# An RK4 scan on one core: `pre` computed in two halves, each with its own semaphore

## The diff under test

`pre` is computed by two VectorE instructions of 32 columns instead of one of 64, each with a semaphore of its own. The closing of the first half waits for the first, that of the second half for its product and then for the second.

```diff
-tl_ready, a_ready, pre_ready, coupled = sems("tl_ready"), sem("a_ready"), sem("pre_ready"), sems("coupled")
+tl_ready, a_ready, pre_ready, coupled = sems("tl_ready"), sem("a_ready"), sems("pre_ready"), sems("coupled")
...
-                dve.scalar_tensor_tensor(pre, a_ps, LAST_CUBE if k == K - 1 else -H * G_TIMES[k] / 3.0, on, ALU.mult,
-                                         ALU.add).then_inc(pre_ready, 1)
+                for h in range(2):
+                    dve.scalar_tensor_tensor(half(pre, h), half(a_ps, h), LAST_CUBE if k == K - 1 else -H * G_TIMES[k] / 3.0,
+                                             half(on, h), ALU.mult, ALU.add).then_inc(pre_ready[h], 1)
...
             def close_large(n, k, h):
                 if h == 0:
-                    dve.wait_ge(pre_ready, n + 1)
-                dve.wait_ge(coupled[h], n + 1)
+                    dve.wait_ge(pre_ready[0], n + 1)
+                    dve.wait_ge(coupled[0], n + 1)
+                else:
+                    dve.wait_ge(coupled[1], n + 1)
+                    dve.wait_ge(pre_ready[1], n + 1)
```

## The computation

```python
def derivative(q, p, drive, coupling, bias):
    dq = q - q ** 3 / 3.0 - p + drive + jnp.tanh(q) @ coupling.T + bias
    dp = EPSILON * (q + ALPHA - BETA * p)          # 0.08, 0.7, 0.8
    return dq, dp

def rk4_step(q, p, drive, coupling, bias):         # DT = 0.01
    dq1, dp1 = derivative(q, p, ...)
    dq2, dp2 = derivative(q + 0.5 * DT * dq1, p + 0.5 * DT * dp1, ...)
    dq3, dp3 = derivative(q + 0.5 * DT * dq2, p + 0.5 * DT * dp2, ...)
    dq4, dp4 = derivative(q + DT * dq3, p + DT * dp3, ...)
    q = clip(q + DT / 6.0 * (dq1 + 2 * dq2 + 2 * dq3 + dq4), -20, 20)
    p = clip(p + DT / 6.0 * (dp1 + 2 * dp2 + 2 * dp3 + dp4), -20, 20)
    return q, p
# x + trace of q over the 256 steps; q and p start at cond (16 x 512)
```

## Where the time went without the edit

| | before |
|---|---|
| median of 3 runs | 1607.56 us |
| the profiled execution: time, span | 1607.27 us, 1605.2 us |
| granted TensorE clock, mean | 1.0 of full speed |
| VectorE (DVE) busy | 1421.0 us, 89% |
| ScalarE (ACT) busy | 1099.9 us, 69% |
| TensorE matmul (PE) busy | 1197.8 us, 75% |
| GpSimd (POOL) busy | 1025.1 us, 64% |
| chain that ended last | VectorE 66%, ScalarE 22%, issue 11% |
| pre, line 483 | 768 at a mean of 218 ns and 256 at 224 ns |

### Profiler output for the unedited kernel

One profiled execution on the slowest core, in us unless ns is written; L12 is line 12 of the kernel. 1 busy time (PEld: TensorE's weight loads), 2 busy tenths in 40 slices (PEclk: granted clock), 3 DMA queues, 4 the chain that ended last, 5 costly groups with the idle time before them and its releaser, 6 DMA issues.

```text
span 1605.2 us, 93243 instructions
## 1 busy us (share of the span) xinstructions
PE 1197.8 (75%) x33045; PEld 1032.6 (64%) x33045; DVE 1421.0 (89%) x11685; ACT 1099.9 (69%) x7553; POOL 1025.1 (64%) x3331
## 2 busy tenths in 40 slices
PE   3777777777777777777777777777777777777776
PEld 3666666666666666666666666666666666666665
DVE  7888998888888989888888888888898988888987
ACT  3677667776667776676766676667777666767675
POOL 2666666666666666666666666666666666666664
DMA  1000000000000000000000000000000000000000
GB/s 48 4 17 17 17 9 12 17 17 17 17 4 17 17 17 17 9 12 17 17 17 17 4 17 17 17 17 5 16 17 17 17 17 4 17 17 17 10 5 15
DMA packets 9741, 23.82 MB, mean 15 GB/s; under 512 B 548, under 2 KB 552, under 8 KB 9272
## 3 DMA queue, kind: packets, MB, share of 16 engines
q1 hardware_dynamic: 9272, 17.86, 4.2%
HBM read 9.47 MB, written 8.39 MB: 11 GB/s over the span
## 4 chain that ended last, share of the span: by engine, by line
DVE 66%; ACT 22%; issue 11%; DMA 0%; PE 0%; DVEq 0%; POOL 0%
ACT t_hilo L302 15%; DVE rough L493 15%; DVE t_hilo L460 13%; DVE pre L483 12%; DVE tf_ps L475 5%; ACT tf_ps L305 4%; DVE q_all L455 4%; DVE r_new L487 3%; DVE q_raw L501 3%; DVE tf_ps L473 3%; DVE y_nat L510 2%; DVE t_lo_top L460 2%; DVE q_ps L501 2%; ACT hd L290 1%; ACT q_m L297 0%
## 5 line engine op out<-in xcount | busy, mean ns | idle before, releaser
L242 PE MATMUL g_ps<-t_hilo,w_lo 128*128 128x16 f16 x12288 | 550.3, 175 | 177.4 <-ACT t_hilo L302 162.1
L302 ACT ACTIVATE t_hilo<-rough 128x32 f16<-128x32 f32 x2048 | 374.8, 227 | 395.3 <-DVE rough L493 363.1
L242 PEld LDWEIGHTS g_ps<-t_hilo,w_lo 128*128 128x128 f16 x12288 | 449.7, 105 | 256.3 <-ACT t_hilo L302 249.1
L247 PE MATMUL g_ps<-t_hilo,w_hi 128*128 128x32 f16 x12288 | 505.6, 189 | 0.0
L247 PEld LDWEIGHTS g_ps<-t_hilo,w_hi 128*128 128x128 f16 x12288 | 409.3, 105 | 8.1
L242 PE MATMUL g_ps_odd<-t_hilo,w_lo 128*128 128x16 f16 x4096 | 251.8, 177 | 206.0 <-ACT t_hilo L302 199.1
L460 DVE CUSTOM_DVE_ANT_1 t_hilo<-tf_ps,t_hilo 128x32 f16<-128x32 f32 x2048 | 307.4, 188 | 99.6 <-ACT tf_ps L305 34.3
L242 PEld LDWEIGHTS g_ps_odd<-t_hilo,w_lo 128*128 128x128 f16 x4096 | 188.8, 106 | 282.7 <-ACT t_hilo L302 282.7
L403 POOL TENSOR_SCALAR r<-r_new,r_bounds 128x64 f32<-128x64 f32 x255 | 100.2, 393 | 301.8 <-DVE r_new L487 301.8
L493 DVE SCALAR_TENSOR_TENSOR rough<-g_ps,pre 128x32 f32<-128x32 f32 x1536 | 254.4, 188 | 11.7 <-issue 1.8
L305 ACT ACTIVATE tf_ps<-q_ps 128x32 f32<-128x32 f32 x1536 | 209.8, 180 | 1.0 <-DVE q_ps L501 0.8
(11 more groups left out here) (81 smaller groups left out, 2283.2 us busy)
## 6 DMA issues: line engine op xcount, KB each, us to landing
x_nat<-in_x SPq DMA_DIRECT2D x32, 256.0 KB
out<-y_nat SPq DMA_DIRECT2D x32, 256.0 KB
c_nat<-in_L_cond_coupling SPq DMA_DIRECT2D x1, 1024.0 KB, 5.4
cond_nat<-in_cond SPq DMA_DIRECT2D x1, 32.0 KB, 5.2
bias_nat<-in_L_cond_bias SPq DMA_DIRECT2D x1, 2.0 KB
```

Source lines behind the costliest of these rows:

```text
L242: return pe.matmul(g_ps(n, j // HJ)[:, j % HJ, 1, :], w_lo[:, k, j * P:(j + 1) * P], t_hilo[n % 2][:, k, 0, :], start=(j % HJ == 0 and k = ...
L247: return pe.matmul(g_ps(n, j // HJ)[:, j % HJ, :, :], w_hi[:, k, j * P:(j + 1) * P], t_hilo[n % 2][:, k, :, :], start=False, stop=(k == J ...
L302: act.activation(t_hi(n, h), half(rough, h), ACT.Tanh, scale=one_over_s).then_inc(th_ready[h], 1)
```

## On the chip

The kernel now needs 1.2% more time.

| | before | after |
|---|---|---|
| median | 1607.63 us (4 runs) | 1626.85 us (4 runs) |
| the profiled span | 1605.2 us | 1624.6 us |
| VectorE busy | 1421.0 us | 1470.9 us |
| one step, median start to start | 6089 ns | 6154 ns |

The ratio is 1.0119 (95% interval 1.0102 to 1.0137): the change makes the kernel 19.2 us slower.

A forecast was written before the change was run, and what follows sets the result against it. VectorE's issue order and dependencies, together with TensorE's large matmuls, were taken to bound the stages. +0.075 - 0.03 = about +0.045 us a step, times 256, is 11 us: 1618 us, range 1605 to 1629.

The forecast's parts named there:

- Stage 2 costs, because `base` already fills the gap behind `pre`.: Stage 2: two halves cost 0.22 us instead of 0.13; all that follows moves by 0.07 to 0.08 us.
- Stages 1 and 3 gain and lose nothing, because the product ends last.: Stages 1 and 3: first rough 0.03 us earlier, second held by the last large matmul's end; nothing gained.
- Stage 0 gains 30 ns, because the second half of `pre` is ready in time.: Stage 0: first rough 0.23 us after pre instead of 0.26, second pre ended in time; gain 0.03 us.
- the second `rough`'s extra wait costs little: At the second rough: its added wait costs little, since pre waits twice already and starts 0.04 us after cubic's end.
- The precedent that the prediction leaned on: At pre: it waits twice already and starts 0.04 us after cubic's end, so an extra wait costs little.
- The sum.: Over one step: +0.075 - 0.03 = about +0.045 us, times 256 is 11 us.
- The way to the other side: Stages 1 and 3 hang on pre too, gaining 0.03 us each: about -4 us, 1604 us; faster by over 0.2%: 0.11.

## Looking back

### Why the prediction was right in direction and too low in size

The kernel took 1626.85 us where 1618 was forecast, with a range of 1605 to 1629: the loss was 19.2 us, not about 11. The main cause of the loss is stage 2 of each step, where VectorE issues back to back ahead of the two `rough` instructions that close the stage: with `pre` in halves there alone the kernel took 10.7 us more. The second is stage 0: halves there alone took 6.3 us more, because the second half of `pre` ends late and is waited for in a separate wait instruction.

The times in ns below are medians over regular steps, counted from the start of the `clip_q` instruction that opens a step.

- **Stage 2 costs, because `base` already fills the gap behind `pre`.** Right in mechanism, and shown. The size was too high for this stage: 75 ns were forecast and 42 measured. The two halves take 195 ns of issue and not 220, since each starts 97 to 98 ns after the one ahead and not 110. The first `rough` came 63 ns later against the stage before. The second came only 33 later: before, it started 24 ns behind the product's semaphore and so hung on the product; now the product had ended when it was due. q came 42 later. It now follows the first `rough`'s result by 34 ns, where it had 22 ns to spare before.
- **Stages 1 and 3 gain and lose nothing, because the product ends last.** Right, and shown: with halves in these two alone the median step stayed at 6089 ns, and the kernel took 1.8 us more, out of irregular steps. A detail was wrong. The first `rough` there doesn't come 30 ns earlier either: it starts 66 ns after a separate wait on the product's first half is over (in stage 1, 2465 and 2531 ns before, 2466 and 2532 with halves in these two stages alone).
- **Stage 0 gains 30 ns, because the second half of `pre` is ready in time.** This step failed, and with it the sentence that the second `rough`'s extra wait costs little. Stage 0 lost 18 ns. The first `rough` did gain 33 ns. But in the full change the second half of `pre` ends at 1108 ns, the separate wait on it is over at 1147, and the second `rough` starts at 1213: 105 ns from end to start. Where the wait belongs to the instruction, as at the first `rough`, the same way takes 34 ns (1011 to 1045). The precedent that the prediction leaned on, `pre` with its two waits at 40 ns behind the cubic, misled: there the late wait is the one declared first, so it belongs to the instruction. With nothing but the order of the two waits exchanged, and halves in stage 0 alone, the kernel took 1604.86 us against 1614.38, and 1608.04 before the change on that chip. So the stage can gain, as the prediction had it, but 23 ns and only with the other order.
- **The sum.** Forecast: +75 - 30 = +45 ns a step. Measured: +42 + 18 + 5 = +65 ns, 16.6 us. A term was missing besides: irregular steps, those more than 60 ns above the median, lie 2.8 us further above it in total than before. That stage 2 was over-sized by 33 ns hid most of the 48 ns that stage 0 was off, so the forecast's nearness to the measured time is in part luck.
- **The way to the other side**, that stages 1 and 3 hang on `pre` and gain 30 ns each, would have made the kernel with halves in these two faster by 15 us. It took 1.8 us more, so this way fell.

The Trainium skill's page Perfetto Trace Analysis, section Identifying Dependency Chains, says that an instruction that waits on multiple engines may have EventSemaphore instructions put ahead of it for the additional conditions. The traces agree: each second `rough` of after, which waits on TensorE and on VectorE, has such a record (1147 ns in stage 0). They also show one where both waits are on VectorE's own results: ahead of `pre` in stage 0, at 682 ns before. The same page, section Per-instruction lifecycle, has an engine's instruction wait in a queue after the sequencer has decoded and pushed it, while a sequencer-only instruction waits in the sequencer ahead of the next one's decoding. That fits the 66 ns behind every separate wait that ended last, and the 34 ns of a wait in the instruction. No run here shows the two parts of the sequencer's time apart.

The irregular steps add 12.5 us before and 15.3 us after. Number VectorE's records in program order, with its separate waits and accumulator reads, and take every 128th: nearly all of these steps hold one, and their delay begins there. It is so for 54 of 55 before the change, 67 of 67 after, 58 of 59 with halves in stage 0 alone, 55 of 56 in stage 2 alone, 63 of 65 in stages 1 and 3 alone. What one costs depends on where it falls, so the same 512 added records brought the total to 14.5 us with halves in stage 0 and left it at 12.5 in stage 2. The instruction queue q14 moved 211 packets before, 215 with halves in one stage, 219 in two and 227 in all four, one more for each 128 added records. That points to the loading of VectorE's program.

What stays open: whether it is the loading itself that holds VectorE at these places. The delays moved with them in all kernels, but no run changed the loading alone.

### What to carry to other kernels

Splitting an operation so that its first consumer starts sooner pays only where the engine stands idle behind it and nothing else ends last. Read that stage by stage from the starts: here one change cost 42 ns in a stage whose gap was already filled, nothing in two whose product ended last, and could have gained 23 ns in one. Where an instruction has two waits, look which of them became a separate instruction, and let the semaphore that comes last be the one that stays with the instruction: here that order was worth 9.5 us over 256 uses. Count added instructions with their separate waits: in a long unrolled kernel they also add places at which VectorE is delayed, here 2.8 us of the 19.2.

### What the runs showed of the hardware

- From a VectorE result's end to the start of an instruction that holds the wait itself: 34 ns (1011 to 1045). Through a separate wait: 39 ns until the wait is over (1108 to 1147) and 66 more until the instruction starts (1213). The 66 ns were the same for waits on VectorE's own result and on TensorE's (2465 to 2531), wherever the separate wait ended last.
- From the rise of TensorE's semaphore to the start of a VectorE instruction that holds the wait: 24 ns (2651 to 2675 in stage 1 before). Through a separate wait: 28 ns and 66 more (1078 to 1106 to 1172 with the two waits exchanged).
- Independent 32-column `pre` instructions started 97 ns apart in stage 2 where nothing held them, but 108 to 109 ns apart in stages 0 and 1, where the first had just been waiting for its input. In stage 2 before, the instruction behind the 64-column one started after 131 ns.
- VectorE's irregular delays come at every 128th of its records (separate waits and accumulator reads counted): 54 of 55 irregular steps before and 67 of 67 after hold such a record. Most made the step 60 to 340 ns longer; right behind VectorE's wait for ScalarE it was no longer.
